# Row maxima in pairs, and two small VectorE steps moved, in the first stage of a perceiver layer

## The chip, the cores and the metric

The kernel runs on one core of a Trainium2 chip. The metric is the device time of one execution in microseconds; the time before is the median of three runs. Engines are named as in the profile: PE (TensorE matmuls), PEld (its weight loads), DVE (VectorE), ACT (ScalarE), POOL (GpSimd) and SP (the DMA queue's engine).

## The reference

For 128 batches, `x` is 32 rows of 128 and `ctx` 257 rows of 128, all in float32. Three sublayers are added onto `x` one after another, each on a layer norm of it:

```python
x = x + _L0_xattn_ref(_layernorm(x, axis=-1), ctx_1024, ctx_1024, fside_SxS2_0)   # 16 heads of 8, K = V = ctx
x = x + _L0_attn_ref(_layernorm(x, axis=-1), ...)                                 # causal self-attention, 32 rows
x = x + _L0_ffn_ref(_layernorm(x, axis=-1), ...)                                  # 8 experts, 2 chosen, GELU, layer norm
```

The first is what the change touches. For each batch it computes `scores = q k^T` of 16 heads (32 x 257 each), `A = softmax(scores / sqrt(8)) * mask`, and `A v`.

## The kernel before

The program has three stages, one behind the other: `perceiver_layer`'s own block (cross-attention, stage 1), `attend` (stage 2) and `mix_experts` (stage 3). All of X stays on the chip between them. Only stage 1 differs after the change.

Stage 1 takes 16 tiles of 8 batches. The 16 heads of 32 rows are 512 score rows a batch. They lie in `SC`, four groups (`NQ` = 4, index `u`) of 128 partitions, each in a PSUM bank of its own with 257 of its 512 columns used. SC exists once, so a batch's scores can be written only when the exponentials of the batch before have read them. Four batches are a half tile (`h`), and `at` = `j % 4` is a batch's place in its half.

Each engine runs its own list of steps in order, written out by hand. They are tied together by semaphores alone; nothing reorders them. For a batch `j` the lists are:

- PE (`steps`, lines 461 to 480): `scores(j)`, with 8 matmuls into SC (L402); `weigh_values(j - 2)` (L434); the transposes of the last two groups of batch `j - 1` and the first two of batch `j` (`turn_probs`, L415, into ETP[1] and ETP[0]); the key transposes of batch `j + 2` (`turn_keys`, L383, into MISC). At `at` 0 the last key's column is turned too (`turn_last`, L422), at 1 `weigh_last` (L446) stands before the probabilities and `turn_queries` (L389) at the end, and at 2 `turn_out` (L456) comes right behind the scores. `turn_queries` waits for `xn`, the normalised rows of the next half.
- ACT (lines 553 to 562): a copy of the keys of batch `j + 1` (L526), at `at` 2 also of the outputs (L551) and the queries (L533), then four exponentials (L545). Each reads one group of SC, with the negated row maximum as its bias, and leaves its row sums in `den` through a second instruction, the accumulator read. After the second and the fourth it increments `exp_sb`, on which `turn_probs` and the next `scores` wait.
- DVE (lines 645 to 669): `maxima(j)`, four reductions (L605), then `keep_probs` (L614) for the second pair of batch `j - 1` and the first pair of batch `j`: it multiplies ETP by the mask into Et. Between them come small steps: layer norm for the next half (`norm_stats` L579, `norm_mean` L585 and `norm_var` L592 at `at` 0, `normalise` L599 at 1), `invert` (L625, the reciprocals of `den`) at 1, `keep_last` (L622, reads MISC) at 0, `own_outputs` (L634) at 2 and `turn_tile` (L643) once a tile.
- POOL: the power for the norm (L307), the block form of the queries (`place_queries`, L332) and of the last rows (L315).
- SP: loads of ctx, of its last rows and of x. `load_x` of a half waits until `xn` was computed from the half before in the same buffer.

`max_sb` counts the maxima (four a batch) and `exp_sb` the pairs of exponentials.

Of the kernel before, what the change touches and what calls it, by code (L numbers as in the profile page):

```python
# [9 lines left out]
ALU = mybir.AluOpType  # L10
ACT = mybir.ActivationFunctionType
AX = mybir.AxisListType
# [3 lines left out]
S = 257  # L16
# [7 lines left out]
NQ, HQ = 4, 4  # L24
# [10 lines left out]
def perceiver_layer(nc, x, ctx, fmask, Wq, bq, Wk, bk, Wv, bv, Wo, bo, gate_w, w1, b1, w2, b2, ln_g, ln_b, out):  # L35
    with ExitStack() as es:
# [66 lines left out]
        with ExitStack() as s1:  # L103
            def sb1(name, shape, dt=F32):
                return s1.enter_context(nc.sbuf_tensor(name, shape, dt))

            def ps1(name, shape):
                return s1.enter_context(nc.psum_tensor(name, shape, F32))

            def sem1(name):  # L110
                return s1.enter_context(nc.semaphore(name))
# [16 lines left out]
            neg_max = sb1("neg_max", [P, 2, NQ])  # L128
# [10 lines left out]
            SC = ps1("SC", [P, NQ, 512])  # L139
# [17 lines left out]
            sc_ps, max_sb, exp_sb = sem1("sc_ps"), sem1("max_sb"), sem1("exp_sb")  # L157
# [20 lines left out]
            def run_tiles(steps, eng):  # L178

                steps(0, True, False)  # L180
                with eng.Fori(1, T - 1) as t:
                    steps(t, False, False)
                steps(T - 1, False, True)

            def batch_after(t, j, n):

                return (t, j + n) if j + n < TB else (t + 1, j + n - TB)

            def batch_before(t, j, n=1):

                return (t, j - n) if j >= n else (t - 1, j + TB - n)

            def half_after(t, h):

                return (t, 1) if h == 0 else (t + 1, 0)

            def half_before(t, h):

                return (t, 0) if h == 1 else (t - 1, 1)
# [319 lines left out]
            @block.scalar  # L519
            def _(act):  # L520
                def keep_keys(t, j):
                    b = TB * t + j
                    act.wait_ge(kt_ps, b + 1)
                    if j % HB == HB - 1 and not (isinstance(t, int) and t == T - 1 and j == TB - 1):
                        act.wait_ge(qt_ps, 2 * t + j // HB + 2)
                    act.activation(Kt[:, j, 0:KT * P], MISC[:, 0:KT * P], ACT.Copy).then_inc(kt_sb, 1)  # L526

                def keep_queries(t, h):
                    m = 2 * t + h
                    act.wait_ge(qt_ps, m + 1)  # L530
                    if not (isinstance(t, int) and m == 0):
                        act.wait_ge(q_bd, m)
                    act.activation(Qt[:, :, :].rearrange("p j l -> p (j l)"), MISC[:, QT_AT], ACT.Copy).then_inc(qt_sb, 1)  # L533

                def exponentials(t, j, first=False):
                    b, m = TB * t + j, 2 * t + j // HB
                    h = j // HB
                    for s in range(2):
                        if s == 0 and j % HB == 0 and not first:
                            act.wait_ge(lastt_ps, m - 1)  # L540
                            act.wait_ge(rden_set, m - 1)
                        for u in range(2 * s, 2 * s + 2):
                            at = NQ * (j % HB) + u
                            act.wait_ge(max_sb, NQ * b + u + 1)
                            i = act.activation(E[:, h, at, :], SC[:, u, 0:S], ACT.Exp,  # L545
                                               bias=neg_max[:, j % 2, u:u + 1], accum_out=den[:, h, at:at + 1])
                        i.then_inc(exp_sb, 1)

                def keep_sums(t, h):
                    act.wait_ge(av_full, 2 * t + h + 1)  # L550
                    act.activation(O_c[:, :, :], AV[:, :, :], ACT.Copy).then_inc(o_c, 1)  # L551

                def steps(t, fresh, final):
                    for j in range(TB):
                        h, at = j // HB, j % HB
                        if at == 2 and not (fresh and h == 0):
                            keep_sums(*half_before(t, h))
                        if not (final and j == TB - 1):
                            keep_keys(*batch_after(t, j, 1))
                        if at == 2 and not (final and h == 1):  # L560
                            keep_queries(*half_after(t, h))
                        exponentials(t, j, first=fresh)

                act.wait_ge(qt_ps, 1)
                keep_keys(0, 0)
                keep_queries(0, 0)

                act.wait_ge(dve_set2, 2)
                act.activation(lag_ln[:, :], lag[:, :], ACT.Ln).then_inc(act_set2, 1)
                act.wait_ge(act_set2, 1)  # L570
                act.activation(lag_ln[:, :], lag_ln[:, :], ACT.Copy, scale=DECAY).then_inc(act_set2, 1)
                run_tiles(steps, act)
                keep_sums(T - 1, 1)

            @block.vector
            def _(dve):
                def norm_stats(t, h):
                    dve.wait_ge(x_in[h], 16 * (t + 1))
                    dve.bn_stats(xstat[:, :], xh[:, h, :]).then_inc(xstat_sb, 1)  # L579

                def norm_mean(t, h):
                    m = 2 * t + h
                    dve.wait_ge(xstat_sb, m + 1)
                    dve.nop(nofuse=True)
                    dve.bn_aggr(xmv[:, :], xstat[:, :]).then_inc(xmean_sb, 1)  # L585
# [8 lines left out]
                def normalise(t, h, first=False):  # L594
                    m = 2 * t + h
                    dve.wait_ge(xrs_sb, m + 1)
                    if not first:
                        dve.wait_ge(qt_ps, m)
                    dve.tensor_scalar(xn[:, :], xh[:, h, :], xmv[:, 0:1], xrs[:, 0:1], ALU.subtract, ALU.mult).then_inc(xn_sb, 1)  # L599

                def maxima(t, j):
                    b = TB * t + j
                    dve.wait_ge(sc_ps, b + 1)
                    for u in range(NQ):
                        dve.tensor_reduce(neg_max[:, j % 2, u:u + 1], SC[:, u, 0:S], AX.X, ALU.max,  # L605
                                          negate=True).then_inc(max_sb, 1)

                def keep_probs(t, j, s, first=False):
# [8 lines left out]
                def keep_last(t, h):  # L617
                    m = 2 * t + h
                    dve.wait_ge(lastt_ps, m + 1)
                    if not (isinstance(t, int) and m == 0):  # L620
                        dve.wait_ge(av_full, m)
                    dve.tensor_tensor(last_Et[0:HB * NQ, :], LAST, mask_last[:, :], ALU.mult).then_inc(lastt_sb, 1)  # L622

                def invert(t, h):
                    dve.reciprocal(rden[:, :], den[:, h, :]).then_inc(rden_set, 1)  # L625
# [19 lines left out]
                def steps(t, fresh, final):  # L645
                    for j in range(TB):
                        h, at = j // HB, j % HB
                        more = not (final and h == 1)
                        behind = not (fresh and h == 0)
                        if at == 0 and more:  # L650
                            norm_stats(*half_after(t, h))
                        maxima(t, j)
                        if at == 1 and behind:
                            invert(*half_before(t, h))
                        if at == 1 and more:
                            normalise(*half_after(t, h))
                        if at == 0 and more:
                            norm_mean(*half_after(t, h))
                        if not (fresh and j == 0):
                            keep_probs(*batch_before(t, j), 1, first=fresh and j <= 2)  # L660
                        if at == 0 and more:
                            norm_var(*half_after(t, h))
                        if at == 0 and behind:
                            keep_last(*half_before(t, h))
                        if at == 2 and behind:
                            own_outputs(*half_before(t, h))
                        if at == 3 and behind and h == 0:
                            turn_tile(t - 1)
                        keep_probs(t, j, 0, first=fresh and j <= 1)
# [44 lines left out]
                dve.wait_ge(dve_set, 9)  # L714
                dve.wait_ge(cleared, 2)
                run_tiles(steps, dve)
                keep_probs(T - 1, TB - 1, 1)
                keep_last(T - 1, 1)
# [953 lines left out]
```

## Time and profile before

| | |
|---|---|
| median of 3 runs | 979.76 us (979.43 to 980.51) |
| profiled execution | 979.43 us, span 977.7 us |
| PE, DVE, ACT, POOL busy | 85%, 85%, 68%, 46% of the span |
| stage 1 | about the first 0.46 of the span |
| mean granted TensorE clock | 0.971 |

The span is from the first to the last recorded instruction; the profiled execution's own time lies 1.7 us above it. Busy times are sums of instruction durations, with overlaps counted once. Neighbours on one engine overlap: the profile shows an instruction until its result is written, and the next has by then begun. So four maxima of 418 ns that follow each other take 1.42 us. The duration says when a waiting engine can go on, and the distance from start to start says what the engine's own time is.

### The profile page before, as it was taken

The numbers are of one execution on the slowest core, as the hardware profiler recorded it, in microseconds if no ns is written. First come the engines' busy times: TensorE is split into PE (matmuls) and PEld (weight loads), VectorE is DVE, ScalarE is ACT, GpSimd is POOL, SyncE is SP. The second block draws the span as 40 slices with busy tenths as digits, with TensorE's granted clock in tenths as the row PEclk, the third lists the DMA queues.
The fourth block names the chain that finished last, engine by engine and source line by source line (L and its number), as shares of the span: only waits on it lengthen the run. The fifth ranks groups of instructions, "written<-read, shape, count | busy, mean of one in ns | idle before, by whom it ended". The sixth has DMA issues, their size and how long they took to land. (4 is left out here: it accounts for less than half of the span.)

```text
span 977.7 us, 30213 instructions
## 1 busy us (share of the span) xinstructions
PE 828.2 (85%) x9453; PEld 668.0 (68%) x9453; DVE 829.6 (85%) x2343; ACT 661.4 (68%) x2102; POOL 448.4 (46%) x437
## 2 busy tenths in 40 slices
PE   4989889898889988896788888887989889889892
PEld 2666656666666666664678888887888788788782
DVE  4888889888898988986688887874899999999994
ACT  3677777777677777774676666663777677677674
POOL 3222222222222222221454444443677887787785
PEclk9999999999999999999799998999999999999997
DMA  3221111111111111131000000000000000000000
GB/s 85 75 73 49 48 39 49 36 49 48 36 49 41 46 49 38 49 104 61 1 1 0 0 0 0 0 1 1 1 7 11 5 5 11 5 5 11 5 5 17
DMA packets 32695, 27.26 MB, mean 28 GB/s; under 512 B 3548, under 2 KB 32408, under 8 KB 32664
## 3 DMA queue, kind: packets, MB, share of 16 engines
q1 hardware_dynamic: 32664, 26.87, 9.5%
q8 instruction: 17, 0.28, 0.1%
q14 instruction: 14, 0.11, 0.0%
HBM read 24.76 MB, written 2.10 MB: 27 GB/s over the span
## 5 line engine op out<-in xcount | busy, mean ns | idle before, releaser
L545 ACT ACTIVATE E<-SC,neg_max 128x257 f32<-128x257 f32 x512 | 235.9, 474 | 101.7 <-DVE neg_max L605 101.7
L605 DVE TENSOR_REDUCE neg_max<-SC 128x1 f32<-128x257 f32 x512 | 181.9, 418 | 36.4 <-PE SC L402 33.6
L415 PE MATMUL ETP<-ident,E 128*128 128x128 f32 x1024 | 162.8, 287 | 37.7 <-ACT E L545 37.3
L614 DVE TENSOR_TENSOR Et<-ETP,mask_T 128x512 f32<-128x512 f32 x256 | 172.6, 684 | 15.9 <-PE ETP L415 14.8
L415 PEld LDWEIGHTS ETP<-ident,E 128*128 128x128 f32 x1024 | 109.4, 142 | 88.3 <-issue 78.7
L1337 PE MATMUL PO<-W,hid 128*128 128x128 f32 x1024 | 138.1, 278 | 18.8 <-ACT hid L1378 18.8
L1402 ACT ACTIVATE Y<-Z,zb,zs 128x128 f32<-128x128 f32 x256 | 111.0, 485 | 59.9 <-DVE zb L1557 59.9
L1337 PEld LDWEIGHTS PO<-W,hid 128*128 128x128 f32 x1024 | 131.4, 192 | 29.0 <-issue 21.6
L1326 PE MATMUL PH<-xT,W 128*128 128x256 f32 x512 | 135.1, 387 | 0.5 <-ACT xT L1370 0.5
L1378 ACT ACTIVATE hid<-PH,b1c 128x256 f32<-128x256 f32 x256 | 105.5, 463 | 19.4 <-PE PH L1326 17.8
L545 ACT ACTIVATION_READ_ACCUMULATOR E<-SC,neg_max 128x1 f32 x512 | 103.8, 203 | 0.0
L332 POOL TENSOR_TENSOR Qbd<-Qt,hh_scaled 128x512 f32<-128x512 f32 x32 | 40.9, 1277 | 131.1 <-ACT Qt L533 131.1
L402 PE MATMUL SC<-Kt,Qbd 32*128 32x257 f32 x1024 | 93.2, 433 | 2.0 <-DVE out_bias L708 0.6
L1326 PEld LDWEIGHTS PH<-xT,W 128*128 128x128 f32 x512 | 87.8, 192 | 9.7 <-ACT xT L1370 0.7
L434 PE MATMUL AV<-Et,V 128*32 128x128 f32 x2048 | 83.6, 279 | 0.1
L1228 POOL TENSOR_TENSOR XB<-xn,b2r 128x512 f32<-128x512 f32 x64 | 81.4, 1275 | 0.8 <-DVE xn L1453 0.8
L1234 POOL TENSOR_TENSOR zr<-zv,neg_half 128x8 f32<-128x8 f32 x32 | 60.0, 1875 | 39.6 <-DVE zv L1543 39.6
L1567 DVE TENSOR_TENSOR U<-Y,gr 128x512 f32<-128x512 f32 x64 | 71.2, 1112 | 5.4 <-POOL acc L1240 2.9
L307 POOL TENSOR_TENSOR xrs<-xvar,neg_half 128x1 f32<-128x1 f32 x32 | 17.6, 549 | 119.5 <-DVE xvar L592 119.5
L434 PEld LDWEIGHTS AV<-Et,V 128*32 128x32 f32 x2048 | 49.9, 109 | 32.6 <-DVE Et L614 26.6
L526 ACT ACTIVATE Kt<-MISC 128x256 f32<-128x256 f32 x128 | 49.2, 385 | 25.9 <-PE MISC L383 17.8
L1086 PE MATMUL PY<-Wo,Oc 128*128 128x128 f32 x256 | 40.0, 321 | 29.2 <-DVE Oc L853 29.2
(163 smaller groups left out, 1551.3 us busy)
## 6 DMA issues: line engine op xcount, KB each, us to landing
V<-in_ctx_dram SPq DMA_DIRECT2D x64, 256.0 KB, 2.7
xh<-in_x_dram SPq DMA_DIRECT2D x32, 64.0 KB, 2.2
last_rep<-in_ctx_dram SPq DMA_DIRECT2D x128, 2.0 KB
X<-in_x_dram SPq DMA_DIRECT2D x32, 64.0 KB
out_dram<-Xo SPq DMA_DIRECT2D x64, 32.0 KB, 1.5
W<-in_L_ffn_w_dram SPq DMA_DIRECT2D x1, 1024.0 KB
W<-in_L_ffn_w_dram SPq DMA_DIRECT2D x2, 512.0 KB
b2r<-in_L_ffn_b_dram SPq DMA_DIRECT2D x1, 512.0 KB
```

The costliest lines, as they stand in the source:

```text
L402: i = pe.matmul(SC[:, g, 0:S], Qbd[r, j // HB, j % HB, :, :].rearrange("p q l -> p (q l)"), Kt[r, j, :], start=True, stop=True)
L415: i = pe.transpose(ETP[s][:, c:c + P], E[:, j // HB, NQ * (j % HB) + 2 * s + u, k * P:(k + 1) * P], ident[:, :])
L434: i = pe.matmul(AV[32 * g:32 * g + 32, j % HB, :], V[:, j, k, 32 * g:32 * g + 32], Et[:, 2 * (j % 2) + g // 2, g % 2, k, :], start=(j % HB ...
L545: i = act.activation(E[:, h, at, :], SC[:, u, 0:S], ACT.Exp, bias=neg_max[:, j % 2, u:u + 1], accum_out=den[:, h, at:at + 1])
L605: dve.tensor_reduce(neg_max[:, j % 2, u:u + 1], SC[:, u, 0:S], AX.X, ALU.max, negate=True).then_inc(max_sb, 1)
L614: dve.tensor_tensor(Et[:, 2 * (j % 2) + s, :, :, :].rearrange("p u k c -> p (u k c)"), ETP[s][:, :], mask_T[:, :, :, :].rearrange("p u k c ...
L1228: pool.tensor_tensor(XB[:, 2 * p:2 * p + 2, :, :], xn[:, :, :].unsqueeze(1).to_broadcast([P, 2, 2, D]), b2r[:, 2 * p:2 * p + 2, :].unsquee ...
L1326: i = pe.matmul(PH[x % 2][:, a, :], W1[:, x, a * P:(a + 1) * P], xT[:, :], start=True, stop=True)
L1337: i = pe.matmul(PO[p % 2][:, 2 * (x % 2) + e, :], hid[:, x % 2, a, e * P:(e + 1) * P], W2[:, x, a, :], start=(a == 0), stop=(a == FH - 1))
L1378: i = act.activation(hid[:, x % 2, a, :], PH[x % 2][:, a, :], ACT.Gelu, bias=b1c[:, FH * x + a:FH * x + a + 1])
L1402: i = act.activation(Y[:, p % 2, k, :], Z[:, p, k, :], ACT.Identity, scale=zs[:, p // 2, f:f + 1], bias=zb[:, p // 2, f:f + 1])
L1567: dve.tensor_tensor(U[:, k, :, :].rearrange("p (x e) d -> p x e d", x=2), Y[:, k, :, :].rearrange("p (x e) d -> p x e d", x=2), gr[:, 2 * ...
```

## The change

DVE's four reductions of a batch become two, each over two groups of SC (two PSUM banks, 2 x 257 elements a partition) with two maxima as output. `max_sb` then counts two a batch. ACT waits once for each pair of exponentials, and does so ahead of the two waits that the first batch of a half has besides, where it waited before each exponential. On DVE, at `at` 1, `invert` and `normalise` move from right behind the maxima to behind the first `keep_probs`.

```diff
@@ exponentials (ACT)
                     for s in range(2):
+                        act.wait_ge(max_sb, 2 * b + s + 1)
                         if s == 0 and j % HB == 0 and not first:
                             act.wait_ge(lastt_ps, m - 1)
                             act.wait_ge(rden_set, m - 1)
                         for u in range(2 * s, 2 * s + 2):
                             at = NQ * (j % HB) + u
-                            act.wait_ge(max_sb, NQ * b + u + 1)
                             i = act.activation(E[:, h, at, :], SC[:, u, 0:S], ACT.Exp,
                                                bias=neg_max[:, j % 2, u:u + 1], accum_out=den[:, h, at:at + 1])
@@ maxima (DVE)
-                    for u in range(NQ):
-                        dve.tensor_reduce(neg_max[:, j % 2, u:u + 1], SC[:, u, 0:S], AX.X, ALU.max,
+                    for s in range(2):
+                        dve.tensor_reduce(neg_max[:, j % 2, 2 * s:2 * s + 2], SC[:, 2 * s:2 * s + 2, 0:S], AX.X, ALU.max,
                                           negate=True).then_inc(max_sb, 1)
@@ steps (DVE)
                         maxima(t, j)
-                        if at == 1 and behind:
-                            invert(*half_before(t, h))
-                        if at == 1 and more:
-                            normalise(*half_after(t, h))
                         if at == 0 and more:
                             norm_mean(*half_after(t, h))
                         if not (fresh and j == 0):
...
                         if at == 0 and behind:
                             keep_last(*half_before(t, h))
+                        if at == 1 and behind:
+                            invert(*half_before(t, h))
+                        if at == 1 and more:
+                            normalise(*half_after(t, h))
```

What stands at the "..." is `keep_probs` for the second pair of the batch before, and `norm_var`.

## Rows read from the trace of the kernel before

**Rows 1.** The page: engines' busy time, and TensorE's granted clock in 40 slices.
```profile
PE 828.2 (85%) x9453; PEld 668.0 (68%) x9453; DVE 829.6 (85%) x2343; ACT 661.4 (68%) x2102; POOL 448.4 (46%) x437
PEclk9999999999999999999799998999999999999997
```

**Rows 2.** Stretches: length, busy PE, PEld, DVE, ACT, POOL, granted clock, DMA share, GB/s.
```profile
200.53:214.09 13.56, 12.17 (x206) 8.32 (x205) 11.96 (x31) 9.81 (x38) 3.19 (x4) 1.00 0.12 39
495.00:540.00 45.00, 36.78 (x288) 35.65 (x287) 38.34 (x72) 31.36 (x77) 22.36 (x19) 0.94 0.00 0
```

**Rows 3.** Waits, 100 to 400 us: waiter, releaser, us in total, times, longest.
```profile
ACT E L545 <- DVE neg_max L605: 64.8, 88, 0.9
DVE neg_max L605 <- PE SC L402: 20.9, 65, 0.6
PEld SC L402 <- ACT E L545: 9.9, 45, 0.3
PEld SC L402 <- issue: 7.4, 44, 0.2
PE MISC L383 <- DVE last_Et L622: 4.7, 22, 0.2
```

**Rows 4.** The page's groups, DVE on PSUM: count, busy us, mean ns, idle before.
```profile
L605 DVE TENSOR_REDUCE neg_max<-SC 128x1 f32<-128x257 f32 x512 | 181.9, 418 | 36.4 <-PE SC L402 33.6
L614 DVE TENSOR_TENSOR Et<-ETP,mask_T 128x512 f32<-128x512 f32 x256 | 172.6, 684 | 15.9 <-PE ETP L415 14.8
```

**Rows 5.** Groups by line and shape, the other reductions (stage 2, from SBUF).
```profile
L841 DVE TENSOR_REDUCE sm<-E 128x16 f32<-128x512 f32 x32 | 21.7, 680 | 1.6
L830 DVE TENSOR_REDUCE mx<-E 128x16 f32<-128x512 f32 x32 | 21.4, 668 | 0.1
```

**Rows 6.** DVE's timeline, batches at 1, 2 and 0: start, us, instruction, [idle before].
```profile
200.53 1.42 DVE L605 TENSOR_REDUCE neg_max<-SC 128x1 f32<-128x257 f32 x4 [0.61 <-PE SC L402]
201.87 0.24 DVE L625 RECIPROCAL rden<-den 128x16 f32<-128x16 f32 x1
202.03 0.25 DVE L599 TENSOR_SCALAR xn<-xh,xmv,xrs 128x128 f32<-128x128 f32 x1
202.53 1.29 DVE L614 TENSOR_TENSOR Et<-ETP,mask_T 128x512 f32<-128x512 f32 x2 [0.25 <-PE ETP L415]
203.97 1.42 DVE L605 TENSOR_REDUCE neg_max<-SC 128x1 f32<-128x257 f32 x4 [0.15 <-PE SC L402]
...
210.50 1.42 DVE L605 TENSOR_REDUCE neg_max<-SC 128x1 f32<-128x257 f32 x4
...
212.56 0.27 DVE L622 TENSOR_TENSOR last_Et<-MISC,mask_last 16x128 f32<-16x128 f32 x1
```

**Rows 7.** Timelines of PE, PEld and ACT in the same half.
```profile
201.84 1.09 PE L415 MATMUL ETP<-ident,E 128*128 128x128 f32 x8
202.88 0.14 PEld L389 LDWEIGHTS MISC<-ident,xn 128*128 128x128 f32 x1
203.19 0.31 PEld L402 LDWEIGHTS SC<-Kt,Qbd 32*128 32x128 f32 x8 [0.17 <-issue]
204.43 0.48 ACT L545 ACTIVATE E<-SC,neg_max 128x257 f32<-128x257 f32 x1 [0.58 <-DVE neg_max L605]
204.90 0.47 ACT L545 ACTIVATE E<-SC,neg_max 128x257 f32<-128x257 f32 x1
206.15 0.21 ACT L545 ACTIVATION_READ_ACCUMULATOR E<-SC,neg_max 128x1 f32 x1
206.42 0.31 PEld L402 LDWEIGHTS SC<-Kt,Qbd 32*128 32x128 f32 x8 [0.20 <-ACT E L545]
209.71 0.32 PEld L402 LDWEIGHTS SC<-Kt,Qbd 32*128 32x128 f32 x8 [0.27 <-ACT E L545]
212.94 0.20 PEld L383 LDWEIGHTS MISC<-ident,V 128*128 128x128 f32 x2 [0.42 <-issue]
213.31 0.31 PEld L402 LDWEIGHTS SC<-Kt,Qbd 32*128 32x128 f32 x8 [0.17 <-issue]
```

## What the change should do, predicted before it ran

> **What bounds the kernel now.** I read the page first: its busy shares and its slices [rows 1]. PE and DVE both stand at 85%, and TensorE's clock is full (2.4 GHz) all through stage 1, which is the first 0.46 of the span and the only stage the diff touches. The table by stretches says the same of one half tile: in 13.56 us, PE is busy 12.17, DVE 11.96 and ACT 9.81, at a granted clock of 1.00 [rows 2]. No engine is full, so the step is not set by load alone but by a loop, and the waits tell which [rows 3]. Over 300 us with 88 or 89 batches, DVE waits for the scores before the maxima 65 times, ACT waits for the maxima before the exponentials 88 times (64.8 us, 0.74 each), and PE waits for the exponentials before the next scores 45 times, which is every second batch. The other 44 times PE comes to the scores later than the exponentials, held by its own queue ("issue"). SC has one set of buffers, so the loop is closed: scores, first maximum, four exponentials, next scores.
>
> The timelines of one half tile show the loop [rows 6, 7]. I call its four batches by their place in the half: A (`at` 0), B (1), C (2), D (3). Time runs from the start of a batch's scores on PE. In C they start at 203.19. The maxima start at 203.97 (+0.78) and the first exponential at 204.43 (+1.24, that is 0.46 after the maxima's start, where one maximum takes 0.418 by [rows 4]). The second exponential starts at 204.90. The last accumulator read ends at 206.15 + 0.21 = 206.36 (+3.17, 1.93 after the first exponential), and D's scores start at 206.42. So C takes 3.23 us, and D takes 3.29 (206.42 to 209.71) with the same loop. A takes 3.60 (209.71 to 213.31). In it the exponentials end at about +3.17, but PE must first transpose the next keys (212.94), which overwrite part of the MISC bank that DVE's `keep_last` reads, and that ends at 212.56 + 0.27 = 212.83. B takes 3.44 (its maxima started at 200.53, so its scores at 199.75; C's are at 203.19). There PE's queue is full: it has `weigh_last` on top, its eight probability transposes only start at 201.84, and after the keys come the queries (weight load 202.88) and C's scores. 3.44 + 3.23 + 3.29 + 3.60 = 13.56.
>
> **The paired maximum, cost of one.** It reads 2x257 elements from two PSUM banks and writes two. The trace has no such reduction, so I bound it. DVE's two PSUM rows, 418 ns for 257 elements and 684 ns for 512 [rows 4], give 1.04 ns an element and 686 ns for 514. Two reductions of 512 elements from SBUF took 668 and 680 ns [rows 5]. The low end is then 668. The high end is two separate ones, 836. I take 686, where both kinds of row lie. The first exponential can start 0.686 - 0.418 = 0.27 us later than before (bounds 0.25 and 0.42). The second pair costs nothing: it starts about 0.60 later (Et's instructions of 0.684 follow each other at 0.605, 1.29 for two [rows 6]) and ends at +0.78 + 1.29 = +2.07, while the third exponential, two steps of 0.455 behind a first at +1.51, is due at +2.42. DVE itself is freed earlier: the four take 1.42 now, the two 1.29, so 0.13 us less a batch.
>
> In the loops of C and D all of 0.27 lies on the path, since PE's next scores start 0.06 to 0.12 after the last accumulator read [rows 7]. The transposes of the first pair move with it by 0.27 and the keys behind them end just before the exponentials do, as now. There are 32 C and 32 D: 64 x 0.27 = **17.3 us**.
>
> In A the saving and the loss meet. DVE reaches `keep_last` 0.13 earlier, so the keys could go at 212.81 and the next scores at 213.18. But the exponentials now end at 210.50 + 0.73 + 1.93 = 213.16 and release the scores at about 213.25. Before it was 213.31, so A gains 0.06 in 32 places: **-1.9 us**.
>
> **The waits of ACT.** One wait per pair instead of per exponential, now put ahead of the two others that a half's first batch has. Those two are long met. The second maximum was there 0.334 after the first ((1.42 - 0.418) / 3), earlier than the 0.455 from one exponential to the next, so no wait removed had stalled anything. What it could bring is at most the 0.09 us between an accumulator read's start and the next exponential's, for two of four: 0.18 a batch, 64 x 0.18 = 11.5 us. I take 0, as nothing in the rows shows these 0.09 to be due to a wait, and keep 11.5 for the range.
>
> **The move of `invert` and `normalise`.** Nothing is added: one reciprocal (0.24) and one tensor_scalar (0.25) a half go behind `keep_probs` of the batch before, and thereby behind a wait. Now, in B, they use a gap: maxima to 201.95, reciprocal 201.87, xn 202.03 to 202.28, then DVE idles 0.25 until PE's transposes let it read ETP at 202.53 [rows 6]. These transposes start at 201.84 and are bound by PE's queue, so they come no earlier. After the change DVE idles from about 201.8 to 202.53 instead, does Et (next instruction 0.61 later, 203.14), the reciprocal (next 0.16 later) and xn from 203.30 to 203.55. Who waits for xn is PE: `turn_queries` had its weight load at 202.88, 0.60 after xn was ready. A weight load after DVE's `keep_last` came 0.11 behind it (212.83 to 212.94), so it goes at 203.66, and C's scores, 0.31 behind as now (202.88 to 203.19), at 203.97. B becomes 0.78 us longer. Queued behind the waiting transpose are C's scores, `turn_out` and everything else of C, so nothing absorbs it. The paired maximum in B is hidden beneath: it puts the exponentials' end at 201.26 + 1.93 = 203.19, which would release C's scores at 203.25, before 203.97. The cost if PE went no later than the exponentials is thus 0.06. `invert` itself has a distant reader (`own_outputs`, in C), and the queries' users (ACT's copy, POOL's `place_queries`) have two batches of room. SP's load of x, released by xn, goes 0.8 later, and its buffer is read two batches on. The move occurs in 31 halves (the last has no next one): 31 x 0.78 = **24.2 us**. Its bounds are 0.06, were the waiting hidden, and 0.95, if PE, standing empty before xn, pays another of the 0.17 it idles ahead of the scores [rows 7].
>
> DVE's second Et of B goes from 203.14 to about 203.46 and ends at 204.15, before C's maxima at 204.75, so the move brings no further delay.
>
> **Sum.** The profiled execution took 979.43 us for a span of 977.7, 0.3 below the median of 979.76. 979.4 + 17.3 - 1.9 + 24.2 = **1019 us**, half tiles of 14.8 us for 13.56. If the start and the last half behave a little differently it is within 1 us.
>
> **What a rule would say.** The Trainium skill (VectorE: DVE Perf Modes, section on the TRN2 errata) gives a PSUM source 120 cycles besides its elements, paid per instruction, so by that page one paired maximum is an estimated 660 ns against 393 for one of 257. The delay of the first exponential by it is 267 ns, and the load taken from DVE 0.25 us a batch, with which rival 1 below would give 979.4 - 32 = 947 us. The rows have the same delay, and 0.13 for the load, as neighbours on DVE overlap in the trace. The same skill (Perfetto Trace Analysis, section Optimizing Scalar/DVE Operations) says that grouping helps where the engine is saturated, and that where it isn't but makes bubbles on others, breaking instructions up lets work finish sooner. That speaks against this change; by that rule, the trace agrees, as DVE waited 65 times of 88 at this very instruction [rows 3].
>
> **Rivals.**
> 1. *DVE's load is the bound* (faster, 5%). Its share is 88% in a half [rows 2], level with PE, and the change takes 0.13 us from it in each of 128 batches: 979.4 - 16.6 = 963 us. It decides if DVE's in-order queue, and not the loop, sets when scores are released. For it speaks A, where DVE's `keep_last` holds PE (22 times of 22 halves, [rows 3]); against it, the idle time ahead of the maxima in B, C and D. The skill's page on trace analysis has it as its main rule (section Identifying the Most-Contended Engine: work on the engine with the highest occupancy).
> 2. *The move is free* (8%). If xn were not what PE waits for, because the transposes of ETP end sooner than I read, B costs 0.06: 979.4 + 17.3 - 1.9 + 1.9 = 997 us. Against it: xn now must follow Et, and Et followed the transposes by 0.03.
> 3. *The pairing is cheap* (8%). If the 0.18 of ACT comes back with each batch, the pair costs 0.09 in C and D: 979.4 + 5.8 - 1.9 + 24.2 = 1007 us.
> 4. *TensorE loses its clock* (4%). PE idles about 0.5 us more a half in B. In a stretch of the second stage with PE at 82% (36.78 of 45 us) the granted clock was 0.94 [rows 2], a mean of full and half speed. PE would be busy 12.17 of 14.8 here, also 82%. With 6% of stage 1 at half speed, where PE's pieces double, some 10 us are added: 1030 us and above.
>
> **How the numbers follow.** My forecast has 75%, within 1013 to 1028: the low end with ACT's gaps partly back, the high end with a maximum of 836 ns (64 x 0.15 = 9.6 more). The range over the cases, 1003 to 1029, takes in rival 3 and leaves out 1, 2 and most of 4. A measurement tells 0.2% (2 us) from none. Slower by that: 0.94. Within: 0.01. Faster: 0.05.
>
> **What would show it.** The maxima should be 256 of about 686 ns; the ACT wait for them in C and D should grow by 0.27 each; in B, PE should wait for xn (L599's line) about 0.8 us, a wait that isn't there now, and DVE should idle 0.7 ahead of Et there. Scores should follow at 4.22 (B), 3.50 (C), 3.56 (D) and 3.54 us (A). I am wrong if the half is under 14.3 us, if no wait for xn appears, or if the maxima are under 600 ns.

## The result, and the profile after

The changed kernel took a median of 1017.89 us (1016.33 to 1019.23, four runs) against 979.63 us for the kernel before in four runs of its own. The ratio is 1.0389, with a 95% interval of 1.037 to 1.0406: 38.3 us slower, where 1019 us had been forecast. The profiled execution took 1017.28 us, its span is 1015.6 us.

The page of the changed kernel, first its busy time by engine, then the groups that answer to [rows 4] (instructions, busy us, mean ns of one, idle time before them):

```profile
PE 833.8 (82%) x9453; PEld 668.7 (66%) x9453; DVE 818.2 (81%) x2087; ACT 664.7 (65%) x2102; POOL 448.4 (44%) x437
...
L545 ACT ACTIVATE E<-SC,neg_max 128x257 f32<-128x257 f32 x512 | 235.9, 474 | 139.0 <-DVE neg_max L605 139.0
L614 DVE TENSOR_TENSOR Et<-ETP,mask_T 128x512 f32<-128x512 f32 x256 | 175.3, 685 | 64.6 <-PE ETP L415 60.2
...
L605 DVE TENSOR_REDUCE neg_max<-SC 128x2 f32<-128x514 f32 x256 | 165.4, 688 | 35.9 <-PE SC L402 32.9
```

DVE has 256 instructions fewer and is 11.4 us less busy (829.6 before, [rows 1]), and the kernel is slower. A paired maximum takes 688 ns. The time shows as idle time. DVE's idle time ahead of Et went from 15.9 [rows 4] to 64.6 us, and ACT idled 139.0 us for the maxima.

The waits of the changed kernel over 100 to 400 us, to be read beside [rows 3] (waiter, releaser, us in total, times, longest):

```profile
ACT E L545 <- DVE neg_max L605: 83.1, 81, 1.3
DVE Et L614 <- PE ETP L415: 37.9, 82, 0.7
PEld SC L402 <- ACT E L545: 12.9, 61, 0.3
PEld MISC L389 <- DVE xn L599: 12.0, 21, 0.6
```

ACT's wait is 1.03 us each, 0.74 before. PE now comes to the scores later than the exponentials in one batch of four (61 of 81 to 82 wait for them), where it did so in every second. And a wait stands there that the kernel before did not have: PE for `xn`, once in each of 21 halves.

The timeline of DVE, one half tile of the changed kernel, batches A to B to C (start, us, instruction, idle before):

```profile
211.85 1.29 DVE L605 TENSOR_REDUCE neg_max<-SC 128x2 f32<-128x514 f32 x2
...
213.78 0.27 DVE L622 TENSOR_TENSOR last_Et<-MISC,mask_last 16x128 f32<-16x128 f32 x1
214.42 0.69 DVE L614 TENSOR_TENSOR Et<-ETP,mask_T 128x512 f32<-128x512 f32 x1 [0.37 <-PE ETP L415]
215.35 1.29 DVE L605 TENSOR_REDUCE neg_max<-SC 128x2 f32<-128x514 f32 x2 [0.24 <-PE SC L402]
217.35 0.69 DVE L614 TENSOR_TENSOR Et<-ETP,mask_T 128x512 f32<-128x512 f32 x1 [0.71 <-PE ETP L415]
217.96 0.24 DVE L625 RECIPROCAL rden<-den 128x16 f32<-128x16 f32 x1
218.12 0.25 DVE L599 TENSOR_SCALAR xn<-xh,xmv,xrs 128x128 f32<-128x128 f32 x1
218.29 0.68 DVE L614 TENSOR_TENSOR Et<-ETP,mask_T 128x512 f32<-128x512 f32 x1
219.47 1.29 DVE L605 TENSOR_REDUCE neg_max<-SC 128x2 f32<-128x514 f32 x2 [0.50 <-PE SC L402]
...
222.97 1.29 DVE L605 TENSOR_REDUCE neg_max<-SC 128x2 f32<-128x514 f32 x2 [0.24 <-PE SC L402]
...
226.53 1.29 DVE L605 TENSOR_REDUCE neg_max<-SC 128x2 f32<-128x514 f32 x2
...
230.16 1.29 DVE L605 TENSOR_REDUCE neg_max<-SC 128x2 f32<-128x514 f32 x2
...
234.29 1.29 DVE L605 TENSOR_REDUCE neg_max<-SC 128x2 f32<-128x514 f32 x2 [0.50 <-PE SC L402]
```

From maxima to maxima this gives A 3.50 (211.85 to 215.35), B 4.12, C 3.50, D 3.56, the next half's A 3.63 and B 4.13. The first of these two halves begins at j = 4. The next one begins at j = 0, behind the turn of the loop over the tiles. In B, DVE idles 0.71 ahead of Et, where it idled 0.25 [rows 6]; the reciprocal and xn then run in 217.96 to 218.37. PE's weight loads of the same half:

```profile
214.56 0.31 PEld L402 LDWEIGHTS SC<-Kt,Qbd 32*128 32x128 f32 x8 [0.20 <-ACT E L545]
...
217.61 0.25 PEld L383 LDWEIGHTS MISC<-ident,V 128*128 128x128 f32 x2
218.43 0.14 PEld L389 LDWEIGHTS MISC<-ident,xn 128*128 128x128 f32 x1 [0.57 <-DVE xn L599]
218.69 0.31 PEld L402 LDWEIGHTS SC<-Kt,Qbd 32*128 32x128 f32 x8
```

The queries' load goes 0.06 after xn is done, and C's scores directly behind it. B's scores had started at 214.56, so B is 4.13 us for 3.44 before.

### The profile page after: what moved, and what is told of

The parts are those of the page before. It is cut to its first block and busy times, and to the rows that moved or that the text cites. A ratio compares the mean times of both kernels' runs of the same rounds, so it can differ in the third digit from the quotient of the medians.

```text
span 1015.6 us, 29733 instructions
## 1 busy us (share of the span) xinstructions
PE 833.8 (82%) x9453; PEld 668.7 (66%) x9453; DVE 818.2 (81%) x2087; ACT 664.7 (65%) x2102; POOL 448.4 (44%) x437
## 5 line engine op out<-in xcount | busy, mean ns | idle before, releaser
L545 ACT ACTIVATE E<-SC,neg_max 128x257 f32<-128x257 f32 x512 | 235.9, 474 | 139.0 <-DVE neg_max L605 139.0
L614 DVE TENSOR_TENSOR Et<-ETP,mask_T 128x512 f32<-128x512 f32 x256 | 175.3, 685 | 64.6 <-PE ETP L415 60.2
L415 PE MATMUL ETP<-ident,E 128*128 128x128 f32 x1024 | 166.4, 289 | 65.1 <-ACT E L545 53.1
L605 DVE TENSOR_REDUCE neg_max<-SC 128x2 f32<-128x514 f32 x256 | 165.4, 688 | 35.9 <-PE SC L402 32.9
L1337 PE MATMUL PO<-W,hid 128*128 128x128 f32 x1024 | 138.2, 278 | 18.8 <-ACT hid L1378 18.7
```

The lines of the kernel that those rows point to most:

```text
L415: i = pe.transpose(ETP[s][:, c:c + P], E[:, j // HB, NQ * (j % HB) + 2 * s + u, k * P:(k + 1) * P], ident[:, :])
L545: i = act.activation(E[:, h, at, :], SC[:, u, 0:S], ACT.Exp, bias=neg_max[:, j % 2, u:u + 1], accum_out=den[:, h, at:at + 1])
L605: dve.tensor_reduce(neg_max[:, j % 2, 2 * s:2 * s + 2], SC[:, 2 * s:2 * s + 2, 0:S], AX.X, ALU.max, negate=True).then_inc(max_sb, 1)
L614: dve.tensor_tensor(Et[:, 2 * (j % 2) + s, :, :, :].rearrange("p u k c -> p (u k c)"), ETP[s][:, :], mask_T[:, :, :, :].rearrange("p u k c ...
L1337: i = pe.matmul(PO[p % 2][:, 2 * (x % 2) + e, :], hid[:, x % 2, a, e * P:(e + 1) * P], W2[:, x, a, :], start=(a == 0), stop=(a == FH - 1))
```

## The experiments

Each ratio is to runs of the kernel before on the same chip, whose medians lay between 981.2 and 982.1 us, some 2 us above the 979.63 of the result. So ratios are compared, not times; 0.001 is 1 us.

**e1, the paired maxima alone.** The change without the move:

```diff
                         maxima(t, j)
+                        if at == 1 and behind:
+                            invert(*half_before(t, h))
+                        if at == 1 and more:
+                            normalise(*half_after(t, h))
```

with the same four lines taken out again further down.

> The maxima in pairs and one wait per pair on ACT, but invert and normalise stay where they were. Theory (both edits cost, each in its own place): batches C and D become 0.27 us longer, 64 x 0.27 = 17.3; B is then set by the exponentials instead of PE's queue, 3.50 for 3.44, 32 x 0.06 = 1.9; A about -0.5 in all. 979.6 + 18.7 = 998 us. PE does not wait for xn. Rival 1 (the move is free, the pairing carries everything): 1018. Rival 2 (DVE's load matters, pairing gains): below 979.

1002.18 us, ratio 1.0206 (1.0189 to 1.0224): +20.2 us, 18.7 expected. The timeline of DVE in e1 has B, C and D of one half:

```profile
209.34 1.29 DVE L605 TENSOR_REDUCE neg_max<-SC 128x2 f32<-128x514 f32 x2 [0.24 <-PE SC L402]
...
212.91 1.29 DVE L605 TENSOR_REDUCE neg_max<-SC 128x2 f32<-128x514 f32 x2 [0.28 <-PE SC L402]
...
216.41 1.29 DVE L605 TENSOR_REDUCE neg_max<-SC 128x2 f32<-128x514 f32 x2 [0.24 <-PE SC L402]
...
219.97 1.29 DVE L605 TENSOR_REDUCE neg_max<-SC 128x2 f32<-128x514 f32 x2
```

C is 3.50 and D 3.56, as in the whole change. B is 3.57 where 3.50 was expected, 0.13 above 3.44. Both rivals fell: the pairing carries half of the loss, and it gains nothing.

**e2, the move alone.** The kernel before, with `invert` and `normalise` behind the first `keep_probs`.

> Four maxima and four waits as before; only invert and normalise move behind the first keep_probs. Theory: B goes from 3.44 to 4.13 us in 31 halves because PE's queries wait for xn, C, D and A stay: 979.6 + 31 x 0.69 = 1001 us. With e1's difference it adds up to the change's 38.3, less the 1.9 of B that the wait for xn covers: e1 + e2 - before = about 1020. Rival (the move is free): 980.

1001.70 us, ratio 1.0203 (1.0186 to 1.022): +19.9 us, 21.4 expected. Weight loads of B in e2:

```profile
211.29 0.14 PEld L389 LDWEIGHTS MISC<-ident,xn 128*128 128x128 f32 x1 [0.70 <-DVE xn L599]
211.55 0.31 PEld L402 LDWEIGHTS SC<-Kt,Qbd 32*128 32x128 f32 x8
```

B's scores began at 207.43 and C's at 211.55, so B is 4.12. The wait for xn is 0.70 here and 0.57 in the change, since there the pair has already made PE's eight transposes in B longer: their weight loads take 0.99, against 0.85 in e2. e1 and e2 add up to 0.0409 against the change's 0.0389. So 2 us of e1's loss are covered by the wait for xn. The forecast had 31 x 0.06 = 2 us as covered, and e1's B has 31 x 0.13 = 4. The intervals are too wide to tell the two apart.

**e5, only `invert` moved.** The reciprocal goes behind `keep_probs`, `normalise` stays where it was.

> The kernel before with only invert moved behind the first keep_probs; normalise stays. Theory (of the two moved steps only xn has a close reader): as before, within 2 us, and PE's wait for xn does not appear. Rival (the cost of the move is DVE's later second Et, whichever step goes ahead of it): about +6, as the reciprocal's 0.16 us would then be felt 32 times or more.

981.32 us, ratio 1.0005 (0.9991 to 1.0019), and PE's wait for xn is not among its waits. The moved reciprocal costs nothing, so e2's 20 us are those of xn.

**e4, four single maxima, but ACT waits once for both of a pair.**

```diff
                     for s in range(2):
+                        act.wait_ge(max_sb, NQ * b + 2 * s + 2)
                         for u in range(2 * s, 2 * s + 2):
-                            act.wait_ge(max_sb, NQ * b + u + 1)
```

(The new wait stands behind the two of a half's first batch.)

> DVE keeps four single maxima; ACT waits once for both maxima of a pair. Theory (what counts is when the first exponential may start): it starts 0.334 later instead of 0.27, so C and D +0.33 each, 64 x 0.33 = 21.1, B set by the exponentials at 3.56 for 3.44, +3.8, A about +1: 979.6 + 26 = 1006 us, slower than e1 although DVE's instructions are those of before. Rival (the price is the long two-bank reduction itself): 980. Rival (fewer waits on ACT are a gain): the exponentials follow each other at less than 0.45.

1010.02 us, ratio 1.0288 (1.027 to 1.0306): +28.2 us, 26 expected. DVE and ACT in e4, one batch:

```profile
204.66 1.42 DVE L605 TENSOR_REDUCE neg_max<-SC 128x1 f32<-128x257 f32 x4 [0.24 <-PE SC L402]
205.45 0.48 ACT L545 ACTIVATE E<-SC,neg_max 128x257 f32<-128x257 f32 x1 [1.12 <-DVE neg_max L605]
...
205.92 0.47 ACT L545 ACTIVATE E<-SC,neg_max 128x257 f32<-128x257 f32 x1
...
206.37 0.47 ACT L545 ACTIVATE E<-SC,neg_max 128x257 f32<-128x257 f32 x1
...
206.82 0.48 ACT L545 ACTIVATE E<-SC,neg_max 128x257 f32<-128x257 f32 x1
```

DVE's instructions are those of before, yet it is 8 us slower than e1, as the first exponential starts at +0.79 instead of +0.73 (before: +0.46). So it is the first exponential's start that is paid for, and not the form of the reduction. The exponentials still follow each other at 0.45 to 0.47: the removed waits brought nothing.

**e6, single, single, pair.** The first two maxima stay single, the last two are one instruction (arguments at `...` left out), and ACT waits for three counts a batch, the last of them the pair's:

```diff
-                    for u in range(NQ):
+                    for u in range(2):
                         dve.tensor_reduce(neg_max[:, j % 2, u:u + 1], ...).then_inc(max_sb, 1)
+                    dve.tensor_reduce(neg_max[:, j % 2, 2:4], SC[:, 2:4, 0:S], AX.X, ALU.max, negate=True).then_inc(max_sb, 1)
```

> The kernel before with the maxima as single, single, pair (three instructions, three waits on ACT). Theory (only when the first exponential may start counts; the pair is then covered): the pair ends 0.67 + 0.69 = 1.36 us after the maxima's start, the third exponential is due at 0.46 + 0.91 = 1.37, so C, D and B stay; in A DVE reaches keep_last 0.07 earlier, 32 x 0.07 = 2 us less: -2, hardly to be told from none. Rival (any long two-bank reduction costs): C and D up to 0.27 longer, +17.

980.18 us, ratio 0.9991 (0.9975 to 1.0007). The long reduction is there in every batch, this time behind the path, and next to nothing is lost by it. C and D take 3.25 for 3.23, since the third exponential begins 0.47 behind the second instead of 0.45, and A takes 3.54 for 3.60. Groups of e6, 100 to 400 us:

```profile
L606 DVE TENSOR_REDUCE neg_max<-SC 128x1 f32<-128x257 f32 x178 | 67.4, 420 | 22.0 <-PE SC L402 20.3
L608 DVE TENSOR_REDUCE neg_max<-SC 128x2 f32<-128x514 f32 x90 | 61.4, 682 | 0.0
```

**e3, the order of ACT's waits.** The whole change, with the wait for the maxima behind the two that a half's first batch has besides.

> The whole change, but at the first batch of a half ACT's wait for the maxima stands behind its two other waits, as before. The profile of the change has the exponentials of j = 0 start 0.86 after the maxima's start, where all other batches have 0.73. Theory (two long-met waits are handled after the maxima's semaphore): 0.73 at j = 0 too, 15 x 0.13 = 2 us less, 1016. Rival (the loop's turn on ACT is the cause): as the change, 1018, with 0.86 staying.

1018.36 us, ratio 1.0363 (1.0333 to 1.0394), 2.6 us below the change's 1.0389 where 2 were expected, but the intervals overlap. The timelines are clear. In the changed kernel the maxima of j = 0 start at 226.53 and the exponentials at 227.39; in e3, at 224.47 and 225.19:

```profile
227.39 0.48 ACT L545 ACTIVATE E<-SC,neg_max 128x257 f32<-128x257 f32 x1 [1.25 <-DVE neg_max L605]
```

```profile
225.19 0.48 ACT L545 ACTIVATE E<-SC,neg_max 128x257 f32<-128x257 f32 x1 [1.13 <-DVE neg_max L605]
```

The first row is the changed kernel's, the second e3's: +0.86 and +0.72. A at j = 0 is 3.50 in e3 (the next maxima start at 227.97) and 3.63 in the change.

Why does the order matter at the loop's first batch, and not at j = 4? The rows of ACT's sequencer, which handles its waits, show a difference. These are the changed kernel's rows for the two further waits (L541, L542), first at j = 4, then at j = 0:

```profile
L542 ACTq EVENT_SEMAPHORE  x1: 38/38/38, 211.2 to 211.2; - x1
```

```profile
L541 ACTq FUSED_REGOPS  x1: 37/37/37, 227.3 to 227.3; - x1
L542 ACTq EVENT_SEMAPHORE  x1: 17/17/17, 227.3 to 227.3; - x1
```

At j = 4 the sequencer had handled them at 211.2, before the maxima began at 211.85. At j = 0 a register instruction stands there as well, and both ran only once the first paired maximum had ended (226.53 + 0.69 = 227.22). In e3 the last such instruction ran at 223.8, before the maxima. No run changes the register instruction alone.

**e7, `keep_last` early, in the kernel before.** The forecast explained A's 3.60 by DVE's `keep_last`, which stood behind `keep_probs`. The same diff in two kernels tests this:

```diff
                         if at == 0 and more:
                             norm_mean(*half_after(t, h))
+                        if at == 0 and behind:
+                            keep_last(*half_before(t, h))
                         if not (fresh and j == 0):
                             keep_probs(*batch_before(t, j), 1, first=fresh and j <= 2)
                         if at == 0 and more:
                             norm_var(*half_after(t, h))
-                        if at == 0 and behind:
-                            keep_last(*half_before(t, h))
```

> The kernel before with keep_last ahead of keep_probs in A instead of behind it. Theory (A is 3.60 us because PE's key transposes wait for keep_last, which stands behind 0.66 us of other work on DVE): the keys go right behind the probabilities, A is set by the exponentials at about 3.28, 32 x 0.32 = 10 us less: 970. Rival (A is bound by PE's own queue, the wait is incidental): within 2 us of before.

971.78 us, ratio 0.9899 (0.9881 to 0.9916): 9.9 us faster than before. DVE in e7, A and its `keep_last`, then B:

```profile
206.89 1.42 DVE L605 TENSOR_REDUCE neg_max<-SC 128x1 f32<-128x257 f32 x4
208.31 0.25 DVE L622 TENSOR_TENSOR last_Et<-MISC,mask_last 16x128 f32<-16x128 f32 x1
...
210.12 1.42 DVE L605 TENSOR_REDUCE neg_max<-SC 128x1 f32<-128x257 f32 x4
213.56 1.42 DVE L605 TENSOR_REDUCE neg_max<-SC 128x1 f32<-128x257 f32 x4 [0.15 <-PE SC L402]
```

A is 3.23 for 3.60, B 3.44 as before. Over 30 halves that would be 11 us. One batch near the start of the second tile took 4.83 us for 3.43 before, once, which makes up the rest; its cause stays open.

**e8, `keep_last` early, in the changed kernel.**

> The whole change with keep_last ahead of keep_probs as in e7. Theory (in the changed kernel the exponentials end too late for keep_last to matter in A, 3.50 at j = 4 and 3.63 at j = 0): no gain, within 2 us of the change. Rival (keep_last still holds PE in A): 5 us or more below the change.

1018.27 us, ratio 1.0376 (1.0354 to 1.0398), within 2 us of the change. A stays at 3.50 and 3.63. What held A before is hidden under the later exponentials now.

**e10, the consumer moved too.** The whole change, with `turn_queries` in C between the two `turn_probs`, and ACT's copy of the queries in D:

```diff
+                        if at == 2 and not (final and h == 1):
+                            pe.wait_ge(kt_sb, TB * t + j + 2)
+                            turn_queries(*half_after(t, h))
                         turn_probs(t, j, 0, first=fresh and j == 0)
+                        if at == 3 and not (final and h == 1):
+                            pe.wait_ge(qt_sb, 2 * t + h + 2)
                         if not (final and j >= TB - 2):
                             turn_keys(*batch_after(t, j, 2))
-                            if at == 1 and not (final and h == 1):
-                                turn_queries(*half_after(t, h))
```

(`keep_keys` loses its wait for `qt_ps`, and `keep_queries` stands at `at` 3.)

> The whole change, and PE's turn_queries goes from the end of B into C, between the two turn_probs, where PE idles; ACT copies the queries in D. Theory (the move of normalise costs only because PE's queue stood at turn_queries in B): C's scores no longer wait for xn, B falls from 4.13 to 3.50 to 3.57, 31 x 0.6 = 19 us less than the change: about 999, that is the cost of the pairing alone (e1), although normalise still runs late. Rival (late normalise costs by keeping DVE from its other work): stays within 3 us of 1018.

1004.47 us, ratio 1.0236 (1.0218 to 1.0254): 15 us below the change, 19 expected. B's and C's scores on PE, and xn:

```profile
208.67 0.72 PE L402 MATMUL SC<-Kt,Qbd 32*128 32x257 f32 x8
...
212.17 0.72 PE L402 MATMUL SC<-Kt,Qbd 32*128 32x257 f32 x8
```

```profile
212.22 0.26 DVE L600 TENSOR_SCALAR xn<-xh,xmv,xrs 128x128 f32<-128x128 f32 x1
```

B is 3.50 and C's scores start before xn does. So nearly all of the move's cost was that of the reader in PE's queue. The late `normalise` as such costs 0.03 to 0.04 in C: the maxima start 0.82 after the scores there (212.99 for 212.17) instead of 0.78, as DVE is busy until then. That is 1 us. The rest of the missing 4 us is at the loop's edge: j = 7 took 3.75 us there (scores 215.71 to 219.46) against 3.56 in the change, 15 x 0.19 = 3 us.

**e9, e7 with the queries in C.**

> e7 (four single maxima, keep_last early) with turn_queries in C likewise. Theory (B is 3.44 us since PE's queue is full there; with 0.2 taken out it is set by the exponentials like the others): B about 3.25, 31 x 0.2 = 6 us below e7's ratio of 0.990, near 966 us. Rival (B is held by something else than PE's load): as e7, 972; or the queries delay turn_probs in C and it is slower.

970.88 us, ratio 0.9886 (0.9869 to 0.9904), not to be told from e7. The step did what it should in B: 3.34 (208.72 to 212.06) for 3.44, half of the 0.2 expected. But j = 7 took 3.49 (202.00 to 205.49) where 3.29 was due, as before at the loop's edge:

```profile
202.00 0.72 PE L402 MATMUL SC<-Kt,Qbd 32*128 32x257 f32 x8
...
204.89 0.38 PE L383 MATMUL MISC<-ident,V 128*128 128x128 f32 x2
205.49 0.72 PE L402 MATMUL SC<-Kt,Qbd 32*128 32x257 f32 x8 [0.23 <-issue]
```

The exponentials had ended at 205.18, 0.31 before these scores; before it was 0.12. The rest is named by the rows of PE's sequencer, at the branch that closes the loop, first in e9, then before:

```profile
L181 PEldq COMPARE_BRANCH  x1: 208/208/208, 204.8 to 204.8; - x1
```

```profile
L181 PEldq COMPARE_BRANCH  x1: 215/215/215, 209.0 to 209.0; - x1
```

The branch starts 2.82 after the scores of j = 7 in e9 and 2.62 before, and the next scores follow it by 0.66 to 0.67 in both. In e9 the sequencer has the added wait for `qt_sb` and one more semaphore instruction ahead of the branch. e10 has the same: its branch starts at +3.09, against +2.89 in the change. So the move of `turn_queries` gave 0.1 in B and paid 0.2 once a tile where the loop turns. A kernel without the added wait was not run. e7 is the simplest of the kernels here that beat the one before.

## Why the prediction held, and where it was off

- **The bound** was a loop and not a load. The experiments agree: DVE was made less busy and the kernel slower, e4 left its load alone and lost 28 us, e6 cut it behind the path and gained nothing to be measured. Rival 1 (963 us) fell by this, and rival 2 (the move is free) by e2's 20 us.
- **The paired maximum**, 686 ns from two PSUM rows, was 688. C went from 3.23 to 3.50 and D from 3.29 to 3.56 at the loop's edge, as forecast. The forecast took this D for that of every half. In the other half of a tile it was 3.23 and became 3.50, the same 0.27.
- **The second pair** comes in time: the exponentials of the change follow each other at 0.45 to 0.47, as before. Even in e6, where it ends latest against its reader, it costs 0.02. Rival 3 (ACT's gaps) had no part: 0.45 stayed 0.45.
- **A** was forecast as 0.06 shorter, with exponentials and `keep_last` as neighbours. It was 0.10 shorter at j = 4 and 0.04 longer at j = 0. The latter is a miss of a step: "those two are long met" was said of the two waits that ACT now has behind the maxima, and that they cost nothing. At j = 0 they put the exponentials 0.13 later (e3). The sum was 1 us instead of 2 either way. e7 and e8 show that the forecast's reason for A was right.
- **The move** was the term that was mis-sized: 0.78 us in B forecast, 0.69 measured (4.13 for 3.44). Two latencies taken from other places were each too long by 0.05: xn to its weight load 0.06 instead of 0.11, and from there to the scores 0.26 instead of 0.31. The 0.26 shows in the change and in e2, where PE idles before xn, and about 0.31 before and in e1, where it does not; no run shows the reason. Over 31 halves that is 3 us.
- **B under the pair alone** was to cost 0.06 and cost 0.13 (e1), since the second four of PE's eight transposes also wait for the late exponentials: the eight matmuls take 1.22 us for 1.09 before [rows 7]. In the whole change the wait for xn covers it.
- **The clock** (rival 4): the mean was 0.972 and 0.971 before. PE was busy 84% of 20 to 480 us and kept the full 2.4 GHz there, a granted clock of 1.00. (A mean of 0.94 would have been 12% at half speed, where the forecast has 6%.)

```profile
20.00:480.00 460.00, 386.35 (x6193) 260.93 (x6196) 363.44 (x724) 308.82 (x1184) 111.76 (x139) 1.00 0.17 50
```

By rows, two halves take 29.43 us (maxima from 204.86 to 234.29) for 27.07 before (200.53 to 227.60). That is 1.18 a half and 38 us in 32; measured were 38.3.

The Trainium skill (Perfetto Trace Analysis, section Optimizing Scalar/DVE Operations) has grouping as a help where an engine is saturated, and breaking up instructions where it is not and makes others wait. The runs agree: a pair costs 20 us ahead of the first exponential (e1) and nothing to be measured behind it (e6). The Trainium skill (Perfetto Trace Analysis, section Identifying the Most-Contended Engine) has it that the engine with the highest occupancy is optimized first. Taken by itself that does not say what to shorten here: e1 took 11.6 us of work from DVE, which is 88% busy in a half [rows 2], and lost 20 us, and e7 left DVE's instructions as they were and gained 10.

## What to carry to other kernels

Where engines hand one buffer round in a closed loop, as here, the price of an instruction is the time until its first reader may start, and grouping belongs where the reader is already busy. A step moved behind a wait must be costed at the queue of its reader, and not only at its own: the reciprocal moved for nothing, xn for 20 us. And a wait of 0.2 us that comes once in every half (`keep_last`, 22 of 22 halves) was worth 10 us, by moving one instruction ahead of another. By the rows of e9, an added wait can cost where a loop turns even if it never blocks.

## What the runs showed of the hardware

One reduction over two PSUM banks (2 x 257 elements, float32) took 688 ns. By the two PSUM rows of before, one of 514 elements in a row is an estimated 686, so the change of bank cost nothing visible. From the end of DVE's xn to PE's weight load 0.06 us passed. Not expected: two waits that had long been met, put behind one that blocks, delayed ACT's next instruction by 0.13 us at the first batch after the loop's turn (e3) and not at all in the middle of the loop, where the sequencer had handled them 0.6 us before the maxima began. And from the start of PE's branch at the loop's turn to the next scores 0.66 to 0.67 us passed at most turns in the kernel before, the change, e1, e7, e9 and e10.
